# A graph attention block: node groups in ascending size, layer norms by ACT's accumulators, and a new order of work on DVE

## The diff under test

- `ORDER` becomes ascending in size. In the node stage the statistics of later nodes are taken in other iterations.
- The group stage's layer norms: ACT makes the negative mean (Identity with an accumulator), the sum of squares (Square with an accumulator) and the root, a function with a table load of its own; DVE makes the reciprocal and one refining step in small operations. DVE's statistics and POOL's power are gone.
- Softmax: the scores are kept negated; ACT subtracts the extreme by its bias in eight exponentials, one per head, whose accumulators give the denominators. DVE's difference and denominator are gone.
- The last layer's bias is folded into `wf`, with a one added to the transposed norms; its matmuls are gone.
- DVE's order: the norm operations and the first weighing stand ahead of the next keys, and the output of group w-4 is taken in iteration w, in place of that of w-5 in the slot of the next; there are three output buffers for two.

```diff
-ORDER = [NW - 1, NW - 2, *range(NW - 2)]
+ORDER = [*range(NW - 1, -1, -1)]
...
-        LAG = 5
+        LAG = 4
...
# POOL
-            def power(w):
-                pool.wait_ge(veps_done, w)
-                nc.gpsimd.tensor_tensor(rstd[:], veps[:], half[:], ALU.pow).then_inc(rstd_done, 1)
...
-                if FIRST[powered + 3] == g:
-                    powered += 1
-                    power(powered)
-                    if inside(powered - LAG):
-                        scatter(powered - LAG)
+                if FIRST[stored + LAG + 3] == g:
+                    scatter(stored)
+                    stored += 1
...
# PE
                 for c in range(KC):
-                    pe.matmul(p_v[:, 0:D], normT[:, 1, c], wf[:, c], start=c == 0, stop=False)
-                pe.matmul(p_v[:, 0:D], ones[:], bf[:], start=False, stop=True).then_inc(wf_ps, 1)
+                    m = pe.matmul(p_v[:, 0:D], normT[:, 1, c], wf[:, c], start=c == 0, stop=c == KC - 1)
+                m.then_inc(wf_ps, 1)
...
# ACT
             def exponent(w):
-                act.wait_ge(soft_done, 4 * w + 4)
+                act.wait_ge(soft_done, 3 * w + 3)
+                if w:
+                    act.wait_ge(inv_done, w)
                 e = ex0[:, 0:CAP[w]] if w in wide else p_x[:, 0:CAP[w] * H].rearrange("p (s h) -> p s h", h=H)
-                nc.scalar.activation(e, score[w % 2][:, 0:CAP[w]], ACT.Exp).then_inc(exp_done, 1)
+                for h in range(H):
+                    m = nc.scalar.activation(e[:, :, h], score[w % 2][:, 0:CAP[w], h], ACT.Exp, bias=mn[:, h:h + 1],
+                                             scale=-1.0, accum_out=den[:, h:h + 1])
+                m.then_inc(exp_done, 1)
...
+            def moments(w):
+                if w >= 2:
+                    act.wait_ge(shift_done, shifts_before(w) + 1)
+                for n, (y, a, done) in enumerate(((w - 1, res0, res0_done), (w - 3, res1, res1_done))):
+                    if inside(y):
+                        act.wait_ge(done, y + 1)
+                        nc.scalar.activation(norm[:, n], a[y % RSB][:], ACT.Identity, scale=-1.0 / D,
+                                             accum_out=centre[:, n:n + 1]).then_inc(centred, 1)
+                act.wait_ge(centred, CENTRED[w + 1])
+                for n, (y, a) in enumerate(((w - 1, res0), (w - 3, res1))):
+                    if inside(y):
+                        nc.scalar.activation(norm[:, n], a[y % RSB][:], ACT.Square, bias=centre[:, n:n + 1],
+                                             accum_out=squares[:, n:n + 1]).then_inc(squared, 1)
+                act.wait_ge(squared, CENTRED[w + 1])
+                nc.scalar.activation(sd[:], squares[:], ACT.Sqrt, bias=eps[:], scale=1.0 / D).then_inc(sd_done, 1)
...
                     efT_copy(todo[2])
+                if stats(w):
+                    moments(w)
                 if inside(w - 2):
                     gelu(w - 2, 0)
                     gelu(w - 2, 1)
+                if stats(w):
                     table_back()
...
# DVE
             def shifts(w):
+                n = shifts_before(w)
+                dve.wait_ge(sd_done, w - 1)
+                dve.wait_ge(veps_done, w - 1)
+                nc.vector.reciprocal(inv_sd[:], sd[:]).then_inc(rstd_done, 1)
+                dve.wait_ge(rstd_done, 4 * n + 1)
+                nc.vector.tensor_tensor(sq[:], inv_sd[:], inv_sd[:], ALU.mult).then_inc(rstd_done, 1)
+                dve.wait_ge(rstd_done, 4 * n + 2)
+                nc.vector.scalar_tensor_tensor(out=vsq[:], in0=sq[:], scalar=-0.5, in1=veps[:],
+                                               op0=ALU.mult, op1=ALU.mult).then_inc(rstd_done, 1)
+                dve.wait_ge(rstd_done, 4 * n + 3)
                 if w > 2:
                     dve.wait_ge(norm_done, NORMS[w])
-                dve.wait_ge(rstd_done, shifts_before(w) + 1)
-                nc.vector.scalar_tensor_tensor(out=shift[:], in0=mv[:, :, 0], scalar=-1.0, in1=rstd[:],
-                                               op0=ALU.mult, op1=ALU.mult).then_inc(shift_done, 1)
+                nc.vector.scalar_tensor_tensor(out=rstd[:], in0=vsq[:], scalar=1.5, in1=inv_sd[:],
+                                               op0=ALU.add, op1=ALU.mult).then_inc(rstd_done, 1)
+                dve.wait_ge(rstd_done, 4 * n + 4)
+                nc.vector.tensor_tensor(shift[:], centre[:], rstd[:], ALU.mult).then_inc(shift_done, 1)
...
                 if inside(w):
                     scaled(w)
                     masked(w)
-                    maximum(w)
-                    difference(w)
+                    lowest(w)
                 if inside(w - 1):
                     attention(w - 1)
-                if inside(w - 5):
-                    output(w - 5)
+                if w in use_norm:
+                    variances(w)
+                    shifts(w)
+                if w == 1:
+                    final_weights()
+                if len(mine) > 0:
+                    weigh(mine[0])
                 if len(todo) > 0:
                     chunk(todo[0])
-                if w in use_norm:
-                    shifts(w)
-                if len(mine) > 0:
-                    weigh(mine[0])
                 if inside(w - 3):
                     residual1(w - 3)
                 if inside(w - 1):
                     residual0(w - 1)
                 if len(mine) > 1:
                     weigh(mine[1])
-                if inside(w - 3):
-                    statistics1(w - 3)
-                if inside(w - 1):
-                    statistics0(w - 1)
                 for g in mine[2:]:
                     weigh(g)
-                if inside(w - 3):
-                    moments1(w - 3)
-                if inside(w - 1):
-                    moments0(w - 1)
-                if inside(w):
-                    denominator(w)
-                if stats(w):
-                    variances(w)
                 if inside(w):
                     inverse(w)
-                for g in todo[1:]:
+                for g in todo[1:2]:
+                    chunk(g)
+                if inside(w - 4):
+                    output(w - 4)
+                for g in todo[2:]:
                     chunk(g)
```

More of the change, by code:

```diff
@@ L207, in node_stage @@
         COMPARE = [w + 5 for w in INDEX]
+        MEASURES, VARIANCES, POWERS, SHIFTS = {}, {}, {}, {}
+        for g in range(1, NG):
+            start = 0 if g == 1 else 4 if g == 2 else GW * (g - 2) + 1
+            for v in range(GW):
+                MEASURES.setdefault(start + v // 2, []).append(g * GW + v)
+            VARIANCES.setdefault(start + 3, []).append(g)
+            POWERS.setdefault(start + (3 if g == 1 else 4), []).append(g)
+            SHIFTS.setdefault(5 if g == 1 else GW * (g - 1) + 2, []).append(g)
         SORT = COMPARE[-1] + 2
@@ L325, in _ @@
                     fixed(v)
-                if w % GW == 3 and w // GW + 1 < NG:
-                    power(w // GW + 1)
+                for g in POWERS.get(w, ()):
+                    power(g)
                 for j in FIND.get(w, ()):
@@ L710, in _ @@
                     residuals(w)
-                if w // GW + 1 < NG:
-                    ahead(w // GW + 1, w % GW)
+                for v in MEASURES.get(w, ()):
+                    measure(v)
+                for v in MEASURES.get(w, ()):
+                    moments(v)
+                for g in VARIANCES.get(w, ()):
+                    variances(g)
+                for g in SHIFTS.get(w, ()):
+                    shifts(g)
                 for b in range(NB):
@@ L760, in window_stage @@
         warm = sb("warm", [P, 1])
-        mx, den, inv = sb("mx", [P, H]), sb("den", [P, H]), sb("inv", [P, H])
-        we3, wo, wf, w1, w2, b1, bf, ones = (keep[n] for n in ("we3", "wo", "wf", "w1", "w2", "b1", "bf", "ones"))
+        mn, den, inv = sb("mn", [P, H]), sb("den", [P, H]), sb("inv", [P, H])
+        we3, wo, wf, w1, w2, b1 = (keep[n] for n in ("we3", "wo", "wf", "w1", "w2", "b1"))
+        bf, ones = sb("bf", [P, D]), sb("m_ones", [P, P])
+        lnd = sb("o_lnd", [P, KC])
         oab = sb("oab", [P, 2])
@@ L776, in window_stage @@
         hT = sb("hT", [P, FC, P])
-        out = [sb(f"o_out{i}", [P, D]) for i in range(2)]
+        out = [sb(f"o_out{i}", [P, D]) for i in range(OB)]
         p_turn = ps("m_turn", [P, 512])
@@ L794, in window_stage @@
         mask_done, soft_done, exp_done, q_done = sem("mask_done"), sem("soft_done"), sem("exp_done"), sem("m_q_done")
-        den_done, wv_done, agg_done, att_done = sem("den_done"), sem("wv_done"), sem("agg_done"), sem("att_done")
+        inv_done, wv_done, agg_done, att_done = sem("inv_done"), sem("wv_done"), sem("agg_done"), sem("att_done")
         wo_ps, res0_done, w2_ps, res1_done = sem("wo_ps"), sem("res0_done"), sem("w2_ps"), sem("res1_done")
-        stat0_done, stat1_done, veps_done = sem("stat0_done"), sem("stat1_done"), sem("m_veps_done")
```

(97 more changed lines are left out.)

58 lines of the change are left out of this document (11 added, 47 removed).

## The program it belongs to

```python
N, E, D, H, DH, ED, FF = 6250, 106250, 256, 8, 32, 64, 1024    # dst is sorted
y = (x - mean(x)) / sqrt(var(x) + 1e-5)
xn = layernorm(y, ln1_g, ln1_b)
q, k, v = xn @ Wq + bq, xn @ Wk + bk, xn @ Wv + bv             # (N, H, DH)
ep = edge_attr @ We + be                                       # (E, DH)
scores = einsum('ehd,ehd->eh', q[dst], k[src] + ep[:, None, :]) * DH ** -0.5 * edge_weight[:, None]
attn = softmax of scores over the edges of one dst
y = y + alpha * (segment_sum(attn * v[src], dst) @ Wo + bo)
y = y + beta * (gelu(layernorm(y, ln2_g, ln2_b) @ W1 + b1) @ W2 + b2)
x = x + y
return x + layernorm(x) @ Wf.T + bf
```

## Where the time went without the edit

| | us |
|---|---|
| median of 3 runs | 1643.16 (1640.79 to 1643.25) |
| profiled execution: its own time / its span | 1636.26 / 1634.5 |
| busy in the span: PE, DVE, POOL, ACT | 1352.9, 1337.2, 1135.9, 617.8 |
| POOL, gathers of keys and values (L905), first start in the group stage to last | from about 250 to 1543.6 |
| DVE, four passes over the slots (L1211, L1223, L1231, L1273) | 254.0, 255.5, 255.4, 241.3 |
| PE, matmuls of the last layer's bias (L1041), 560 to 1640 us, x88 | 31.1 |
| PE, first matmuls of the MLP's second layer (L1032): idle before them, for DVE's output (L1348) | 49.0 |
| DVE, attention (L1291): idle before it, for PE's sums (L979), 560 to 1640 us | 34.4 |
| DVE, key addition (L1211): idle before it, for the gather, 560 to 1640 us | 34.1 |

### One profiled run, no edit

How to read it: one execution, slowest core, us unless ns; L and a number is a source line. 1 busy time by engine, 2 the same in 40 slices (tenths; PEclk the granted TensorE clock), 3 DMA queues, 4 the chain that set the end, 5 groups by cost and what they waited for, 6 DMA issues and landing times. The chain is left out here.

```text
span 1634.5 us, 21463 instructions
## 1 busy us (share of the span) xinstructions
PE 1352.9 (83%) x7371; PEld 1122.3 (69%) x7371; DVE 1337.2 (82%) x1738; ACT 617.8 (38%) x1415; POOL 1135.9 (69%) x1284
## 2 busy tenths in 40 slices
PE   4777964567898888888888888898988989999995
PEld 2334744456777777777777777777877878788774
DVE  4779305888999999999998989999999999888841
ACT  7736441122233333333342333333333443434432
POOL 2874647767777777777777777777777777777511
PEclk9889985788999999999999999999999999999997
DMA  5766368757777777777777777776776777777500
GB/s 161 240 212 222 139 232 286 225 148 222 232 217 217 212 228 217 209 227 216 220 219 213 222 211 222 207 224 206 215 222 205 214 216 215 211 210 206 153 7 14
DMA packets 110971, 330.79 MB, mean 202 GB/s; under 512 B 21933, under 2 KB 31150, under 8 KB 110734
## 3 DMA queue, kind: packets, MB, share of 16 engines
q0 software_dynamic: 83744, 286.48, 58.6%
q1 hardware_dynamic: 27118, 42.92, 7.4%
HBM read 290.79 MB, written 38.54 MB: 201 GB/s over the span
## 5 line engine op out<-in xcount | busy, mean ns | idle before, releaser
L905 POOL DMA_INDIRECT ring<-kv_table,edge x863 | 827.1, 958 | 272.0 <-issue 260.4
L979 PE MATMUL m_agg<-ring,ident 128*128 128x256 f32 x1726 | 418.8, 392 | 34.9 <-DVE ring L1273 34.5
L979 PEld LDWEIGHTS m_agg<-ring,ident 128*128 128x128 f32 x1726 | 325.3, 196 | 80.4 <-DVE ring L1273 40.2
L1211 DVE TENSOR_TENSOR ring<-ring,m_ep 128x1536 f32<-128x1536 f32 (+3 forms) x165 | 254.0, 1539 | 67.4 <-DMA ring<-kv_table,edge 61.0
L1223 DVE TENSOR_TENSOR ring<-ring,m_x 128x1536 f32<-128x1536 f32 (+3 forms) x165 | 255.5, 1549 | 15.8 <-ACT m_x L1118 4.9
L1231 DVE TENSOR_REDUCE score<-ring 128x48 f32<-128x1536 f32 (+3 forms) x165 | 255.4, 1548 | 8.9
L1273 DVE TENSOR_TENSOR ring<-ring,m_x 128x1536 f32<-128x1536 f32 (+3 forms) x158 | 241.3, 1538 | 3.6 <-ACT m_x L1118 3.6
L1032 PE MATMUL m_v<-w,hT 128*128 128x256 f32 x784 | 191.1, 399 | 49.0 <-DVE o_out L1348 49.0
L969 PE MATMUL m_ep<-we,efT 99*128 99x96 f32 (+3 forms) x1184 | 169.0, 284 | 60.2 <-ACT efT L1101 39.5
L969 PEld LDWEIGHTS m_ep<-we,efT 99*128 99x128 f32 (+2 forms) x1184 | 154.5, 199 | 76.7 <-ACT efT L1101 52.6
L1032 PEld LDWEIGHTS m_v<-w,hT 128*128 128x128 f32 x784 | 151.7, 199 | 78.8 <-DVE o_out L1348 58.3
(11 more groups left out here) (167 smaller groups left out, 1594.2 us busy)
## 6 DMA issues: line engine op xcount, KB each, us to landing
node_table<-nt SPq DMA_DIRECT2D x49, 384.0 KB, 2.8
ring<-kv_table,edge POOLq DMA_INDIRECT x863, 3.7
kv_table<-kv SPq DMA_DIRECT2D x49, 256.0 KB, 2.6
x<-in_x SPq DMA_DIRECT2D x7, 896.0 KB, 7.4
w<-in_W SPq DMA_DIRECT2D x2, 1024.0 KB
blk<-in_dst,blk_no POOLq DMA_INDIRECT x50, 3.8
edge<-in_edges,ptr_i POOLq DMA_INDIRECT x49, 4.9
nd<-node_table,nid POOLq DMA_INDIRECT x49, 5.0
```

Of the source, the lines that this page charges most:

```text
L905: pool.indirect_dma_start(ring[:, PLACE[g] + i, :], None, t["kv"][:, :], bass.IndirectOffsetOnAxis(ap=edge[v % EDB][:, s0 + i, ED + 1:ROW] ...
L979: m = pe.matmul(p_agg[:, 0:D], ident[:], ring[:, PLACE[g] + i, D:2 * D], start=s0 + i == 0, stop=s0 + i == CAP[v] - 1)
L1211: nc.vector.tensor_tensor(a, a, p_ep[g % 2][:, 0:k * DH].rearrange("p (k d) -> p k d", d=DH).unsqueeze(2).broadcast_to([P, k, H, DH]), ALU.add
```

## On the chip

The edit saved 2.2% of the run time.

The changed kernel takes 1604.82 us (median of 4, 1600.94 to 1605.96) beside 1641.97 us for the kernel before on the same chip: a ratio of 0.9776, 95% interval 0.9754 to 0.9798, or 37 us less. The forecast was 60 us less; the time lies inside its range of 1548 to 1618. The profiled execution has a span of 1602.3 us.

A forecast was written before the change was run, and what follows sets the result against it. Prediction: POOL paces the group stage, with DVE and PE close behind. 1643 less 25 us (steady part) and 30 us (end) gives 1588; PE's shorter waits bring perhaps 6 more, so 1582 us, range 1548 to 1618.

The forecast's parts named there:

- That POOL bounds, with DVE and PE close behind: Group stage: POOL sets the pace, waiting next to nothing; DVE busy 92 and PE 90 of 100 us.
- both reliefs: Group stage: the power off POOL, 49 us in all, and less work on DVE, 53 us in all.
- 35 were forecast: PE: the bias matmuls go, about 35 us less work.
- POOL's part of the sum: Steady part of the group stage: of the 49 us taken off POOL, only 25 us counted as gain.
- The price of a power: POOL, group stage: 738 ns and its issue of about 0.30 us, about 1.0 us a group.
- a few us for PE: PE: shorter waits, for the output and the first weighing, bring perhaps 6 us more.
- The tail: Behind POOL's last gather: small groups first let PE's some 75 us of leftovers run under the backlog, 30 us less.
- the new tail: Behind the last gather: one large group and four lagging ones remain, some 45 us.
- The strongest way to the other side: Group stage: DVE waits for eight exponentials, edge copies are held up; 1.5 to 2 us a group, 1655 us; slower 0.05.
- The other half of that rival: Group stage: ACT's longer queue holds up the edge copies; no size of its own; chance of slower 0.05.
- DVE's saving: DVE, group stage: two statistics reads less, a handful of tiny operations more; about 1.1 us a group, 53 us in all.
- ACT's room: ACT, group stage: table load, four passes and seven more exponentials add some 5 us a group, which it has room for.

## Afterwards

### Why the prediction was right in its direction and too large

**The main cause of the outcome.** The kernel before was paced by POOL, which issues one indirect DMA every 1.25 us and waits for other engines only 21.6 us of the 1306.9 between the first and the last gather. The change takes one power per group out of that stream. With only the power taken off POOL (ACT copies the variances in its place, and the root is left out), the kernel before became 26 us faster (0.9842 of its time); with powers on constants put back on POOL, the changed kernel became 36 us slower (0.9997) and so gave back the whole gain of 37 us. The time from the first to the last gather shrank from 1306.9 to 1267.0 us, by 39.9 us, and that is more than the whole difference of the spans, 32.2 us. POOL's time in that stretch, from the profiled executions (us; "issue" and the waits are idle time):

| first to last gather | length | busy | issue | waits for other engines |
|---|---|---|---|---|
| kernel before | 1306.9 | 993.9 | 291.4 | 21.6 |
| kernel before, power taken off POOL | 1278.8 | 956.8 | 299.1 | 22.9 |
| changed kernel | 1267.0 | 947.4 | 299.5 | 20.1 |
| changed kernel, powers put back | 1296.6 | 987.3 | 292.4 | 16.9 |
| changed kernel, DVE work put back | 1300.9 | 948.7 | 294.4 | 57.8 |

In the first four rows the waits hardly move, and the length follows POOL's own instructions: POOL sets the pace. A power in the stream of the kernel before:

```profile
1101.85 0.95 POOL L905 DMA_INDIRECT ring<-kv_table,edge  x1 [0.30 <-issue]
1102.81 0.73 POOL L912 TENSOR_TENSOR o_rstd<-o_veps,o_half 128x2 f32<-128x2 f32 x1
1103.73 1.04 POOL L916 DMA_INDIRECT out<-o_out,nid  x1 [0.19 <-issue]
```

It starts 0.01 us after the gather ends, where a DMA would start after 0.30 us, and the instruction behind it starts at 1103.73 and not at 1103.10. With the output DMA behind it some 0.04 us longer (mean 1043 ns beside 999) it costs about 0.7 us. The table says the same: from the first row to the second, 37.1 us less busy and 7.7 us more issue make 0.64 us for each of the 46 powers, and from the fourth to the third it is 0.71 us. That is 29 to 33 us of the 39.9. The gathers' busy time is 10.1 us less besides (827.1 to 817.0), 6.3 us of it in one gather of 7.24 us near the start of the kernel before, behind a full ring.

**That POOL bounds, with DVE and PE close behind: right for POOL and DVE.** The forecast took both reliefs as given and did not ask what one would be worth without the other. The changed kernel with two statistics reads and a reduce per group put back on DVE without use, 48 us of busy time, took 1.0072 of the kernel before, 48 us more than the change, and POOL's waits rose from 20.1 to 57.8 us (last row of the table). DVE's waits in the changed kernel show why, from 300 to 1490 us: there is hardly a wait for gathers left, where there were 40.2 us before.

```profile
DVE ring L1295 <- ACT m_x L1122: 58.0, 46, 4.8
DVE ring L1237 <- PE m_ep L964: 2.9, 3, 1.5
DVE ring L1249 <- DVE ring L1237: 1.5, 3, 0.5
DVE o_out L1364 <- PE m_v L1037: 0.7, 2, 0.4
```

So DVE and POOL are tied in the changed kernel in this sense: more work on either lengthens it by about as much. That DVE would hold the time where it is if POOL were relieved further follows from its missing slack, but was not run. Before the change DVE had more room: 40.2 us of waits for gathers, enough for the 26 us that freeing POOL alone brought. As an estimate from these traces, the change adds to that room 34 us of busy time saved and 20 us of waits for PE's sums (21.1 to 0.7), and takes from it the 58 us of waits for the exponentials and the 37 us by which the kernel is shorter, so that nothing is left. DVE's lighter load paid for the new wait more than for the gain. PE was the loosest of the three. Its busy time fell from 1352.9 to 1327.7 us, 25 us where 35 were forecast, and between 300 and 1490 us it stood idle 148 us for other engines, while DVE waited for it only 4.3 us.

**POOL's part of the sum: 25 us forecast, 39.9 us measured.** The price of a power was put too high, 1.0 us instead of about 0.7 us; then half of the sum was dropped for fear of the other engines, which was too much. That the two errors went opposite ways is luck. DVE did keep up, because it lost work and because PE's sums no longer hold it up. The latter comes from the first weighing ahead of the next keys: with it put back behind them, the kernel took 0.9904 of the kernel before, 21 us more than the change, with 42.7 us of DVE waiting for PE's sums in place of 0.7 us. The forecast had counted that move only as a few us for PE.

**The tail: 30 us less forecast, 4.7 us more measured. This is the step that failed.** The last gather was 90.9 us ahead of the end before and is 95.6 us ahead now; with the descending order put back alone the changed kernel took 0.9800 of the kernel before, not to be told from the change's 0.9776, with a tail of 90.7 us. The forecast saw PE 94% busy and DVE nearly idle in one window of 20 us and took it for the whole old tail; from 1540 to 1620 us PE was busy 71 of 80 us and DVE 33. It priced the new tail at 45 us to the last output. It was 78.9 us (1506.7 to 1585.6), where the old was 76.4 us (1543.6 to 1620.0). Half of it is the large group itself. The timeline of the changed kernel behind its last gather:

```profile
1506.68 0.94 POOL L911 DMA_INDIRECT ring<-kv_table,edge  x1 [0.30 <-issue]
...
1516.49 0.95 DVE L1257 TENSOR_REDUCE score<-ring 128x24 f32<-128x768 f32 x1
...
1522.19 1.76 DVE L1295 TENSOR_TENSOR ring<-ring,ex 128x1536 f32<-128x1536 f32 x1 [1.41 <-ACT ex L1122]
...
1524.93 9.02 DVE L1295 TENSOR_TENSOR ring<-ring,ex 128x1536 f32<-128x1536 f32 x6
...
1537.21 11.39 PE L974 MATMUL m_agg<-ring,ident 128*128 128x256 f32 x52
...
1548.74 0.48 DVE L1309 SCALAR_TENSOR_TENSOR att<-m_agg,has,inv 128x256 f32<-128x256 f32 x1 [14.38 <-PE m_agg L974]
```

DVE ends the last keys 10.8 us behind the last gather, the last weighing 27 us behind it, and PE, which has the MLP of an earlier group in its fixed order between the sums, ends them 42 us behind it. Only then can the group's attention start, and its output product, MLP and last layer take another 37 us to the last output. The old tail, of small groups with PE's fixed work for each, came to the same. That the order gains by moving PE-bound groups to where a backlog hides them was argued and not shown, and the run with the order alone undone gives it nothing.

**The strongest way to the other side: the wait came, its price did not.** The forecast named DVE's wait for eight exponentials and priced it at 1.6 us a group or more. The trace shows 65.6 us of it, 1.3 us a group. But with a single exponential in place of the eight, so that this wait all but vanished, the kernel took 0.9774 of the kernel before, the same as the change. The waiting moved to the gathers, 43.7 us. By the profiled executions the single exponential gains 6.6 us between the gathers and 3.2 us behind them, so the wait costs at most some 10 us of its 65.6; the rest fills time in which the next keys would not have been there. The other half of that rival, edge copies held up by ACT's longer queue, came too: between 300 and 1490 us PE waited for them 99.1 us, where it had been 41.2. But DVE waited for PE's edge part only 2.9 us (5.5 before), so hardly any of it reached DVE.

**DVE's saving: 53 us forecast, 34 us of busy time measured. ACT's room: right.** DVE's busy time fell from 1337.2 to 1303.0 us in the whole span. The durations of the groups that went add up to 86 us and those of the four new tiny operations to 34 us, so as a sum of durations the 53 us are there. But DVE's instructions overlap at their ends (in the kernel before, one of 0.30 us starts at 1128.54 us and the next at 1128.76), and busy time counts that once. The new ones wait each for the one before it and do not overlap: those of 0.16 us start at 1098.85, 1099.05 and 1099.24 us. ACT's rose from 617.8 to 903.5 us, 56% of the span, 5.8 us a group where "some 5" was said.

For the load of ACT's new root the Trainium skill, "ScalarE: Activation LUTs", section "What ACT_TABLE_LOAD costs", gives about 1283 ns and about 1380 ns of drain besides, 2.66 us for each switch of set. The trace agrees on the load, 1283 ns for each of the 51. It shows no drain of that size: the load at 1112.24 starts 0.01 us behind the end of the instruction before it and ends at 1113.52 us, and the root starts at 1113.54.

```profile
1112.04 0.19 ACT L1179 ACTIVATION_READ_ACCUMULATOR norm<-res,centre 128x1 f32 x1
1112.24 1.28 ACT L1182 ACT_TABLE_LOAD   x1
1113.54 0.30 ACT L1182 ACTIVATE o_sd<-squares,eps 128x2 f32<-128x2 f32 x1
1113.85 1.28 ACT L1160 ACT_TABLE_LOAD   x1
```

The measurement decides: a switch costs 1.3 us here.

What stays open: how the 11 us between freeing POOL alone (26 us) and the whole change (37 us) divide. The traces show where they lie: of the 11.8 us between the second and the third row of the table, 8.9 us are shorter gathers (825.9 to 817.0 us), 6.3 us of these the one long gather, which the kernel with POOL freed still has, and 2.8 us are waits. In the changed kernel with the old order of the groups put back, the longest gather takes 1.53 us, but POOL waits 14.6 us at once for the full ring and not 9.5, so the hold-up of some 15 us is there as before, split otherwise. The runs do not show how the 11 us divide among DVE's lighter load, the earlier weighing, the output's new place and the bias folded away, since the first two were undone only with all the others in place, and the parts of a tie do not add. The output's new place and the folded bias were not run by themselves.

### What to carry to other kernels

Find the engine whose stream has no waits in it, and price what leaves that stream by the distance between starts around it, not by busy time and issue added up. When two engines are tied, a relief of one is worth only what the other's slack allows, and a new wait on the one with slack costs little (58 us of it at most some 10 us here): its busy share does not tell how much slack there is, the list of what it waits for does. Price a tail for the new order from the chain of the item that is now last, step by step, before taking credit for the old one's.

### What the runs showed of the hardware

- An accumulator output of ACT is an instruction of its own: each of the 384 exponentials into PSUM is followed by a read of the accumulator of 187 ns. In sequence a pair starts every 0.31 us at 19 slots (1099.37, 1099.68, 1099.99), so eight take about 2.5 us.
- A small elementwise instruction on POOL starts 0.01 us behind an indirect DMA, and a DMA behind it after 0.19 us; between two DMAs there are 0.30 us. So the power of 0.73 us cost about 0.7 us of POOL's time and not 1.03 us.
- Behind a wait of 9.5 us with the ring full, one gather in the kernel before took 7.24 us, against a median of 0.95 us. With the power off POOL it was the same, 7.24 us behind 9.9 us. The cause is not known.
